# A second, shorter list of edges for the later hops of a graph kernel, with the first hop's sums scattered behind the third gather

**Profiler page.** One profiled execution on the slowest core, in us unless ns is written; L12 is line 12 of the kernel. 1 busy time (PEld: TensorE's weight loads), 2 busy tenths in 40 slices (PEclk: granted clock), 3 DMA queues, 4 the chain that ended last, 5 costly groups with the idle time before them and its releaser, 6 DMA issues.

```text
span 2007.7 us, 15353 instructions
## 1 busy us (share of the span) xinstructions
PE 1026.2 (51%) x3969; PEld 700.3 (35%) x3969; DVE 1323.3 (66%) x3061; ACT 468.6 (23%) x989; POOL 1419.7 (71%) x1304
## 2 busy tenths in 40 slices
PE   0989737872770353407020069888458767613100
PEld 0334414441430353406020035545257767613000
DVE  6989949998999774727364653435667788875000
ACT  0954301110110341405121122222112233311000
POOL 7887777775778484855757277777277777777776
PEclk9985555555555676859565555555555555655555
DMA  7008611110002231303100600000001110100000
GB/s 261 11 11 286 216 12 13 13 13 9 12 13 67 89 112 64 119 21 121 42 27 8 193 4 4 22 13 13 29 22 27 27 24 25 27 11 11 11 11 10
DMA packets 65924, 101.54 MB, mean 51 GB/s; under 512 B 35491, under 2 KB 54693, under 8 KB 65060
## 3 DMA queue, kind: packets, MB, share of 16 engines
q1 hardware_dynamic: 23074, 74.87, 10.7%
q0 software_dynamic: 40832, 12.83, 4.6%
q10 hardware_dynamic: 1922, 12.80, 1.6%
HBM read 55.72 MB, written 52.06 MB: 54 GB/s over the span
## 4 chain that ended last, share of the span: by engine, by line
POOL 41%; DVE 30%; issue 16%; PE 8%; DMA 3%; SPq 2%; ACT 0%; POOLq 0%; DVEq 0%; PEld 0%; PEldq 0%; ACTq 0%
POOL A_src L626 17%; POOL A_msg L694 11%; POOL out L733 10%; DVE work L1279 9%; DVE work L1290 6%; PE bank L1078 4%; POOL edge_sums L707 4%; DVE A_sum L1378 2%; DVE A_dst L1279 2%; DVE stat L1290 1%; DVE A_msg L1279 1%; SPq L489 1%; PE bank L1035 1%; DVE A_tmp L1279 1%; DVE A_sum L1279 1%
## 5 line engine op out<-in xcount | busy, mean ns | idle before, releaser
L626 POOL DMA_INDIRECT A_src<-table,pos_i x392 | 424.4, 1083 | 193.1 <-issue 122.8
L626 POOL DMA_INDIRECT A_dst<-in_x,dst_i x196 | 225.3, 1149 | 75.4 <-issue 58.3
L1118 PE MATMUL bank<-w2fold,work 65*128 65x384 f32 x392 | 262.2, 849 | 3.6 <-ACT work L811 3.1
L1035 PE MATMUL bank<-ident,work 128*65 128x128 f32 (+2 forms) x592 | 153.0, 390 | 197.0 <-DVE work L1279 106.4
L733 POOL DMA_INDIRECT out<-A_dst,out_i x196 | 201.5, 1028 | 62.4 <-issue 62.4
L1290 DVE TENSOR_REDUCE work<-work 128x96 f32<-128x768 f32 (+5 forms) x245 | 210.4, 907 | 49.6 <-ACT work L840 41.4
L694 POOL DMA_INDIRECT A_msg<-table,idx_next x120 | 147.7, 1231 | 89.0 <-DMA table<-A_sum 50.4
L1035 PE MATMUL bank<-ident,end_col 128*32 128x128 f32 (+2 forms) x16 | 6.0, 377 | 397.0 <-DVE end_col L1335 392.9
L1035 PEld LDWEIGHTS bank<-ident,work 128*65 128x65 f32 (+2 forms) x592 | 98.5, 194 | 260.2 <-DVE work L1279 142.1
L626 POOL DMA_INDIRECT A_src<-x_pos,A_tmp x140 | 145.2, 1037 | 46.6 <-issue 46.3
L1279 DVE TENSOR_TENSOR work<-bank,work 128x256 f32<-128x256 f32 (+1 forms) x392 | 164.0, 477 | 4.6 <-PE bank L1118 4.6
(11 more groups left out here) (298 smaller groups left out, 2231.5 us busy)
## 6 DMA issues: line engine op xcount, KB each, us to landing
work<-in_x SPq DMA_DIRECT2D x26, 960.0 KB
x_pos<-A_sum SPq DMA_DIRECT2D x13, 990.0 KB, 5.3
out<-work ACTq DMA_DIRECT2D x13, 960.0 KB, 3.8
table<-A_dst SPq DMA_DIRECT2D x2, 3136.0 KB, 22.7
table<-A_dst SPq DMA_DIRECT2D x14, 448.0 KB, 4.0
A_src<-table,pos_i POOLq DMA_INDIRECT x392, 2.3
A_tmp<-in_edge_attr_2x SPq DMA_DIRECT2D x49, 112.0 KB
table<-A_tmp SPq DMA_DIRECT2D x7, 462.0 KB, 2.5
```

The costliest lines, as they stand in the source:

```text
L626: pool.indirect_dma_start(out=column(t), out_offset=None, in_=of, in_offset=bass.IndirectOffsetOnAxis(ap=idx[:, t:t + 1], axis=0), bounds_ ...
L1035: return nc.tensor.transpose(out_ap, in_ap, ident[0:n, 0:n])
L1118: last = nc.tensor.matmul(banks[2 + 2 * slot + j][:, 0:PATHS], hidT[:, slot, j * P:(j + 1) * P], w2fold[:], start=True, stop=True)
```

**Old kernel.**

| | before |
|---|---|
| median of 3 runs | 2012.31 us (2007.58 to 2029.45) |
| profiled execution | 2009.45 us |
| its span | 2007.7 us |
| GpSimd (POOL) busy | 1419.7 us, 71% |
| VectorE (DVE) busy | 1323.3 us, 66% |
| TensorE (PE) busy | 1026.2 us, 51% |
| share of the chain of waits that ended last: POOL, DVE, issue, PE | 41%, 30%, 16%, 8% |

**Computes.**

```python
def _L1_gnn_ref(weight, edge_index):          # weight = x, 100,000 x 32
    src, dst = edge_index[0], edge_index[1]
    deg = segment_sum(ones, dst)
    deg_inv_sqrt = where(deg > 0, rsqrt(deg), 0)
    norm = deg_inv_sqrt[src] * deg_inv_sqrt[dst]
    x = acc = weight
    for _ in range(3):
        msgs = norm[:, None] * x[src]
        x = segment_sum(msgs, dst)
        acc = acc + x
    return acc / 4

x = layernorm(x + _L0_gnn_ref(x, edge_weight, edge_attr_3, edge_index, ...))
x = layernorm(x + _L1_gnn_ref(x, edge_index))
x = layernorm(x + _L2_gnn_ref(x, edge_index, edge_attr_32, ...))
x = layernorm(x + _L3_gnn_ref(x, edge_attr3_2x32, src, dst, ...))
```

**Change tried.**

`second_list` makes a second list during the first hop, of the short list's edges that the second and third hop need (22 columns here, room for 24, with a branch that goes back to a list of all 196 columns). It uses the index column that the first table carries, so `table_1` gets a 33rd column too. The second and third hop gather and sum by this list. The first hop's sums stay in `A_sum` and are scattered into `edge_sums`, 60 columns; the sums of the other two hops go by the second list into a new `edge_sums2`, 22 columns. `FIRST_OUT` sets how many of the first scatter's columns leave ahead of the second and of the third gather: here none, so all 60 are issued behind the third gather. Six node chunks are now worked off ahead of the first hop and two ahead of each of the others. The addition of `edge_sums` comes ahead of the block over `A_src`, that of `edge_sums2` is in the norm, and the edge attributes, which share `A_tmp`, are loaded after the norm's tables are stored.

```diff
+FEW2 = 24
+FEWEST2 = 22
+FIRST_OUT = [0, 0]
...
+        edge_sums2 = dram("edge_sums2", (E_PAD, FEAT))
+        tables = [dram(f"table_{k}", (E_PAD, FEAT + 1 if k < 2 else FEAT)) for k in range(5)]
...
-        NODE_PAIRS = [(0, 2, False), (2, 4, False), (4, 6, False), (6, D_CHUNKS // 2, True)]
+        NODE_PAIRS = [(0, 3, False), (3, 4, False), (4, 5, False), (5, D_CHUNKS // 2, True)]
...
-            for zeroed in (edge_sums, tables[1], tables[2]):
+            wide = tables[1].rearrange("(p t) f -> p (t f)", t=T)
+            sp.dma_start(wide[:, 0:T * FEAT], flat(A_dst[:])).then_inc(zeros_stored, 16)
+            sp.dma_start(wide[:, T * FEAT:], A_dst[:, 0:T // FEAT + 1, :].rearrange("p t f -> p (t f)")[:, 0:T]).then_inc(zeros_stored, 16)
+            for zeroed in (edge_sums, edge_sums2, tables[2]):
...
-            for k in (1, 2):
-                sp.wait_ge(table_ready, parts_until(k))
-                table = tables[k].rearrange(main3, t=T)
-                with sp.If(n > FEW):
-                    sp.dma_start(table, A_sum[:]).then_inc(table_stored, 16)
-                with sp.Else():
-                    sp.dma_start(table[:, 0:FEW, :], A_sum[:, 0:FEW, :]).then_inc(table_stored, 16)
-                node_chunks(sp, load_nodes, ahead[k], ahead[k + 1], k == 2)
+            sp.wait_ge(table_ready, parts_until(1))
+            with sp.If(n > FEW):
+                sp.dma_start(tables[1].rearrange(main3, t=T), tmp_wide).then_inc(table_stored, 16)
+            with sp.Else():
+                sp.dma_start(tables[1].rearrange(main3, t=T)[:, 0:FEW, :], tmp_wide[:, 0:FEW, :]).then_inc(table_stored, 16)
+            n2 = sp.value_load(n_short2[0:1, 0:1], min_val=0, max_val=T)
+            node_chunks(sp, load_nodes, ahead[1], ahead[2], False)
+            sp.wait_ge(table_ready, parts_until(2))
+            with sp.If(n2 > FEW2):
+                sp.dma_start(tables[2].rearrange(main3, t=T), A_msg).then_inc(table_stored, 16)
+            with sp.Else():
+                sp.dma_start(tables[2].rearrange(main3, t=T)[:, 0:FEW2, :], A_msg[:, FEW:FEW + FEW2, :]).then_inc(table_stored, 16)
+            node_chunks(sp, load_nodes, ahead[2], ahead[3], True)
+            sp.wait_ge(first_hop_out, 16 * FEWEST)
             sp.wait_ge(short_in, 4)
+            sp.wait_ge(acc_ready, 1)
             for c in range(CHUNKS):
                 sp.dma_start(chunk(A_msg, c), chunk(edge_sums.rearrange(main3, t=T), c)).then_inc(sums_in[c], 16)
+            sp.wait_ge(hop_done, 16 * FEWEST2 * 3)
+            sp.wait_ge(short_in, 5)
+            for c in range(CHUNKS):
+                sp.dma_start(chunk(A_tmp, c), chunk(edge_sums2.rearrange(main3, t=T), c)).then_inc(sums2_in[c], 16)
+            exchange(3, A_dst)
             for a, b in PIECES:
                 sp.dma_start(A_tmp[a:b], edge_attr[a * T:b * T, :].rearrange(main3, t=T)).then_inc(ea_in, 16)
             sp.dma_start(A_tmp[FULL:FULL + 1, 0:REST, :],
                          edge_attr[FULL * T:N_EDGES, :].rearrange("(p t) f -> p t f", p=1)).then_inc(ea_in, 16)
-            exchange(3, A_dst)
...
-            turns = [0]
...
+            def second_columns(move):
+
+                turns["second"] += 1
+                for t in range(FEWEST2):
+                    move(t).then_inc(hop_done, 16)
+                with pool.If(n2 > FEWEST2):
+                    for t in range(FEWEST2, FEW2):
+                        move(t).then_inc(hop_more, 16)
+                    pool.wait_ge(hop_more, 16 * (FEW2 - FEWEST2) * turns["second"])
+                with pool.If(n2 > FEW2):
+                    for t in range(FEW2, T):
+                        move(t).then_inc(hop_rest, 16)
+                    pool.wait_ge(hop_rest, 16 * (T - FEW2) * turns["second"])
                 pool.sem_inc(short_in, 1)
 
             def take_short(column, of, idx):
@@ -696,17 +743,31 @@
                     in_offset=bass.IndirectOffsetOnAxis(ap=idx[:, t:t + 1], axis=0),
                     bounds_check=edge_limit, oob_is_err=False)
 
-            for k in range(3):
-
-                pool.wait_ge(table_stored, 16 * parts_until(k))
-                pool.wait_ge(gather_ok, k + 2)
-                to, idx = (A_msg, idx_next) if k else (msg_wide, idx_short)
-                short_columns(take_short(lambda t: to[:, t, :], tables[k], idx),
-                              None if k else lambda t: max(t - 24, 0) // 15)
+            def put_short(of, idx, column):
+                return lambda t: pool.indirect_dma_start(
+                    out=of, out_offset=bass.IndirectOffsetOnAxis(ap=idx[:, t:t + 1], axis=0),
+                    in_=column(t), in_offset=None, bounds_check=edge_limit, oob_is_err=False)
+
+            pool.wait_ge(table_stored, 16 * parts_until(0))
+            pool.wait_ge(gather_ok, 2)
+            short_columns(take_short(lambda t: msg_wide[:, t, :], tables[0], idx_short), few_done, range(FEWEST),
+                          keep=lambda t: max(t - 24, 0) // 15)
+
+
+            first_out = put_short(edge_sums, out_short, lambda t: A_sum[:, t, :])
+            pool.wait_ge(first_hop_ready, 1)
+            short_columns(first_out, first_hop_out, range(FIRST_OUT[0]))
+            pool.wait_ge(table_stored, 16 * parts_until(1))
+            pool.wait_ge(gather_ok, 3)
+            n2 = pool.value_load(n_short2[0:1, 0:1], min_val=0, max_val=T)
+            second_columns(take_short(lambda t: msg_wide[:, t, :], tables[1], idx2))
+            short_columns(first_out, first_hop_out, range(*FIRST_OUT))
+            pool.wait_ge(table_stored, 16 * parts_until(2))
+            pool.wait_ge(gather_ok, 4)
+            second_columns(take_short(lambda t: A_msg[:, t, :], tables[2], idx2))
+            short_columns(first_out, first_hop_out, range(FIRST_OUT[1], FEWEST))
             pool.wait_ge(acc_ready, 1)
-            short_columns(lambda t: pool.indirect_dma_start(
-                out=edge_sums, out_offset=bass.IndirectOffsetOnAxis(ap=out_short[:, t:t + 1], axis=0),
-                in_=A_tmp[:, t, :], in_offset=None, bounds_check=edge_limit, oob_is_err=False))
+            second_columns(put_short(edge_sums2, out2, lambda t: A_tmp[:, t, :]))
...
-            for window in NODE_PAIRS:
+            nodes(*NODE_PAIRS[0])
+            next_root(1.0)
+            for window in NODE_PAIRS[1:]:
...
+                if first == 0:
+                    pe.wait_ge(count_ready, 2)
+                    turn(banks[6][0:1, 0:P], end_col[:, 0:1], P).then_inc(count_turned, 1)
...
-            def propagate(k, width):
...
+            def first_hop(width):
+
+                a_sum, by = A_sum[:, 0:width, :], bcast(dinv_short[:, 0:width], FEAT)
+                v.tensor_copy(idx_next[:], msg_wide[:, :, FEAT].bitcast(i32))
+                step(scan(a_sum, msg_wide[:, 0:width, 0:FEAT], same_short, ALU.mult, ALU.add, 0.0))
                 seam(a_sum, FEAT, 0, 1, in_first_short, ALU.mult, ALU.add, 0.0)
-                step(tt(a_sum, a_sum, by, ALU.mult))
-                ins = tt(acc, acc, a_sum, ALU.add) if k else v.tensor_copy(acc, a_sum)
-                if k < 2:
+                done(tt(a_sum, a_sum, by, ALU.mult), first_hop_ready, 1)
+                tt(tmp_wide[:, 0:width, 0:FEAT], a_sum, by, ALU.mult)
+
+            def second_list():
+
+                step(v.tensor_copy(idx_f, idx_next[:, 0:FEW]))
+                step(ts(kept2, idx_f, SKIP / 2, ALU.is_lt))
+                step(tt(kept2, kept2, ends_row, ALU.max))
+                step(v.memset(kept2[:, 0:1], 1.0))
+                done(total(end_col[:, 0:1], kept2), count_ready, 2)
+
+                ts(keys2[:, 0, :], slot_key, 32767.0, ALU.add)
...
+                for r in range(FEW2 // 8):
+                    at = slice(8 * r, 8 * r + 8)
+                    for k in range(3):
+                        ins = v.max(out=top2[:, k, at], in_=keys2[:, k, :])
                     step(ins)
-                    done(tt(a_sum, a_sum, by, ALU.mult), table_ready, parts_until(k + 1))
-                else:
-                    done(ins, acc_ready, 1)
-
-            for k in range(3):
+                    for k in range(3):
+                        ins = v.match_replace(out=keys2[:, k, :], in_to_replace=top2[:, k, at], in_values=keys2[:, k, :],
+                                              imm_value=0.0)
+                    step(ins)
+                step(v.tensor_copy(top2_i, top2))
+                few = slice(0, FEW2)
+                step(ts(bits2, top2_i[:, 0, :], 32767, ALU.bitwise_and))
+                step(ts(idx2_new, bits2, -1.0, ALU.mult, 32767.0, ALU.add))
...
+                step(ts(out2[:, few], more2, float(SKIP), ALU.add))
+
+            def use_short_list():
...
+            def use_second_list():
+
+                few = slice(0, FEW2)
+                v.tensor_copy(dinv2[:, few], std[:, few])
+                v.tensor_copy(idx2[:, few], idx2_new)
+                step(v.memset(msg_wide[:, few, :], 0.0))
```

(181 more changed lines are left out.)

**Effect.** Change in run time: -3.2%.

The changed kernel takes 1947.76 us (median of 4 runs, 1945.5 to 1955.6) where the kernel before took 2009.94 us (median of 4, 2006.39 to 2029.45): a ratio of 0.9678, 95% interval 0.961 to 0.9747. The profiled execution took 1948.8 us, with a span of 1947.0 us against 2007.7.

What follows compares the result with a forecast made beforehand. GpSimd was taken to bound the kernel; shorter gathers, less the added and exposed work, start the norm at 1052 instead of 1123.8 us, 72 us earlier. Giving back some 8 leaves 64 us less: 1948 us, range 1928 to 1975.

Steps and rivals of the forecast that it cites:

- The price of a column: GpSimd's gathers and scatters: about 1.55 us per column with gaps; cutting two gathers to 22 columns takes 118 us off the path.
- Two more node chunks ahead of the first hop: VectorE before the first hop: two chunks need 33 us, only 17.0 us is idle, so the hop starts about 16 us late.
- The second list: After the first hop: some 60 short VectorE instructions, a branch and a TensorE turn, 16 us, less 3 for work removed.
- The shorter sums: VectorE's sums in the second and third hops: 24 columns instead of 64, about 7 us less each.
- The long scatter and the third hop's sums: Behind the third gather: the 60-column scatter stays at 93 us, and 13 us of the third hop's sums hide under it.
- The block over `A_src`: Ahead of the norm: about 37 us, formerly hidden under the scatter, now exposed; the 22-column scatter and its load hide under it.
- the 8 us given back: Some 8 us lost to edge attributes loaded after the norm beside the next gathers, and to extra zeroing at the start.

**Why the prediction was right, and which of its steps were off.**

The prediction was 1948 us (1928 to 1975), 64 us less than before; the kernel took 1947.76 us, with a ratio of 0.9678. That the two agree to 0.3 us is luck. The prediction started from a median of 2012.31 us, while the kernel before had 2009.94 beside the changed one; the medians fell by 62.2 us and the spans of the profiled executions by 60.7, and the runs of one kernel spread over 10 to 23 us.

**The main cause.** A hop gathers one row per column of its list, sums them and stores the next table. The second and third hop now gather 22 columns each instead of 60. GpSimd issues one indirect DMA per column, and VectorE, which meanwhile works off other nodes in chunks, is through with them before the last column lands. In the kernel before it then waited 35.2 and 32.5 us for the two gathers:

```profile
DVE A_sum L1378 <- POOLq L691: 67.7, 2, 35.2
```

In the changed kernel these waits are 6.2 and 4.6 us. So each column taken away shortened the path. With the gathers alone put back to 60 columns the kernel took 2056.37 us, 108.6 us more than the changed kernel and 1.9% more than the kernel before; the layer's norm, the point up to which nearly all differs, started 98.3 us later. That is 1.29 us a column. Without the shorter gathers the norm started 38.7 us later than in the kernel before, so the rest of the change, taken together, costs time. It holds gains too: the second hop's sums over 24 columns instead of 64 and its table's store took 11.2 us less, and the third hop's sums now run beside the scatter.

**The price of a column.** The prediction took 1.55 us for every column, from 60 columns that ran beside node chunks, and 118 us for the two gathers. The second gather, to the start of its sums, became 59.4 us shorter, and the third about 57 us (the other 14.9 of the 71.9 us up to the long scatter are the third hop's sums, for which the scatter no longer waits): 116 us, so the sum was right. The 76 columns put back cost only 98.3 us, as most of them were issued when VectorE had no node work left, and then a column takes 1.00 us busy and 0.30 us of gap. Beside node chunks some columns take longer: in that run the one at 841.44 us took 2.51 us beside a two-operand instruction of VectorE at 840.92 that took 2.16 us. The kernel before had four chunks beside each gather, and two of the four have moved elsewhere.

**Two more node chunks ahead of the first hop.** Predicted: the first hop starts 16 us late. Measured: from the first gather to the first hop's scans (the start of its sums) it is 18.1 us more than before. With the two chunks put behind the third hop instead, they started 16.7 us earlier, and the norm 11.1 us earlier, as VectorE was then not through with its chunks until 1008.7 us, 8.9 us after the load of the scattered sums was issued. The step was right.

**The second list.** Predicted: making the shorter list takes 16 us, less 3 for work that goes. Its instructions run from 813.8 to 830.6 us, 16.8 us, and the stretch from the first scans to the second gather grew by 13.9 us. Right, too.

**The shorter sums.** Predicted: 7 us less for each of the two later hops. The stretch from the second hop's scans to the third gather became 11.2 us shorter, so this term was taken too small by 4 us.

**The long scatter and the third hop's sums.** Predicted: 93 us for the scatter of the first hop's 60 columns, with the third hop's sums hidden beneath it. Measured: 92.0 us, and it starts right behind the third gather (last column at 919.4 us, first column of the scatter at 922.2).

**The block over `A_src`.** This work of VectorE and ScalarE stands behind the addition of the scattered sums now and ran beside the scatter before. Predicted: about 37 us now exposed, with the second scatter of 22 columns hidden beneath it. The block took 37.3 us, from 1026.93 to 1064.25. With the second scatter taken out (and its sums left out of the result) the norm started 1.5 us earlier, so it was hidden. Ahead of the block the load and the additions took 12.7 us from the load's issue, where the prediction had 11.

**The step that failed: the 8 us given back.** The prediction had the norm start at 1052 us; it started at 1064.3. It had kept 8 us out of that sum for two things together: the edge attributes, loaded later and beside the next gathers, and the extra zero fill at the start. The runs show the zero fill alone, and it delayed the norm too. The fills stand ahead of the weight loads on SyncE's queue. In the changed kernel the issue of one small weight load took 8.32 us there:

```profile
31.25 8.32 SPq L508 DMA_DIRECT2D gb<-in_L_gnn_b  x1
```

In the kernel before it took 1.36 us. VectorE waited 8.9 us for the weights at 41 us of the span, where it had waited 0.6 us, and the first gather of the hops came 7.6 us later. With all the fills issued behind the weights the wait was gone, the store of the first table was issued 8.9 us earlier and the norm started 10.6 us earlier. The added fill alone was not moved. The edge attributes cost nothing that the traces show: from the first gather of the third layer to the last of the fourth it is 582.8 us before and 583.5 after, and VectorE's first work on them has no wait for them. So the size of the term was about right, and the part of its reason that names the edge attributes wrong. The other 4 to 5 us by which the norm was late lie in several stages by 1 to 2 us each: the first scans at 799.4 us instead of 790 + 7.6, the additions ahead of the block, and the second gather. Nothing made them up: from the norm to the end the span is only 1.2 us shorter than before, so the fall of the span, 60.7 us, stays 3.3 us short of the 64 predicted.

**What it cost to issue the long scatter all together behind the third gather.** In the changed kernel GpSimd issues nothing for 56 us between its first and second gather, the last 24.5 of them with the first hop's sums already there, and nothing for 14.2 us between the second and third. With 16 and 9 of the 60 columns issued in these gaps, the second gather started at 835.5 us instead of 836.1 and the last column of the third at 919.3 instead of 919.4, the norm started 27.3 us earlier, and the kernel took 1930.1 us (1925.88 to 1942.38), 0.9579 of the kernel before.

**What to carry to other kernels.**

Where one engine issues a transfer per column and the others wait for the last, count columns: those taken away ahead of a wait are worth their full price, those added where another engine is the last (here a scatter of 22 columns, worth at most 1.5 us) are nearly free. Put work that nobody waits for into the gaps in which the issuing engine waits for results, not behind them: here 25 columns in such gaps brought the next stage 27.3 us forward. And look at what stands ahead of small loads on a queue: with one more fill of 3136 KB ahead of the weight loads, the stages that need the weights started 7.6 us later.

**What was not expected of the hardware.**

Indirect DMAs on GpSimd that take 1.0 us as a rule took 6.3 to 6.7 us where they started beside one 6.7 us two-operand instruction of VectorE. In the changed kernel, from the timelines of VectorE and GpSimd:

```profile
1033.95 6.69 DVE L1345 TENSOR_TENSOR A_src<-A_src,stat 128x6272 f32<-128x6272 f32 x1
1034.76 6.73 POOL L747 DMA_INDIRECT edge_sums<-A_tmp,nxt_i  x1 [0.30 <-issue]
```

It ends at 1041.5 us, 0.85 us behind the VectorE instruction (of `A_src` and `stat`, both in SBUF). In the kernel before, two scatter columns beside the two such instructions of the same block took 6.29 and 6.42 us. The reduction of the same size at 1026.93 holds nothing: the scatter's columns that start between 1029.6 and 1033.5 us take 0.98 us each. The Trainium skill, "SBUF — State Buffer", section "Who interferes with whom", says that an instruction of VectorE with two SBUF inputs contends with one of GpSimd that reads SBUF, and that a reduction never does; this trace agrees with both. It also says that a probe had not seen such a two-operand instruction stall a DMA issued by GpSimd; here a scatter was held for 5.7 us more than its usual time, and the measurement decides.

In some executions the hold reaches over many instructions. With 25 scatter columns in the gaps, one gather of the third layer lies beside 32 scans that VectorE runs back to back:

```profile
1067.45 14.83 DVE L1444 TENSOR_TENSOR_SCAN A_sum<-not_last,A_msg 128x196 f32<-128x196 f32 x32
1068.65 14.52 POOL L656 DMA_INDIRECT A_src<-table,pos_i  x1 [0.31 <-issue]
```

It ends 0.9 us behind the last scan. With four node chunks ahead of the first hop one took 13.05 us beside the same scans, and with gathers of 60 columns one took 13.06 us beside the scans ahead of the fourth layer. All other gathers that start beside these scans took 1.0 to 1.2 us, but for one in each of four traces that started some 3 us before the last scan ended: these took 3.9 to 4.1 us, and they too ended 0.9 us behind it. From the first gather of the third layer to the last of the fourth it is 582.3 to 584.5 us in the four traces without a gather of 13 us or more and 590.0 to 594.1 us in the three with one, so a hold of this kind costs some 6 to 12 us of the total. Why it comes in one execution and not in another was not tried. Whether it makes the spread among the runs of one kernel is not shown either, as only the profiled execution of each has a trace; the execution with the gather of 14.52 us took 1930.34 us, in the lower half of its kernel's 1925.88 to 1942.38.
